# Self attentions of a two-layer Perceiver: probabilities turned by VectorE in 32x32 blocks, values computed once per tile with a column of ones, averages as 32x32 products on the diagonal of the array

## The chip, the cores and the metric

The kernel runs on one core of a Trainium2 chip. The metric is the device time of one execution in microseconds (us). The kernel before takes 555.93 us, the median of 3 runs (555.52 to 557.77).

## The reference, cut to what matters

The model takes 32 batches of 32 tokens with 128 features (1024 tokens) and a context of 257 keys per batch. Two layers follow each other; each is a cross attention, a self attention and a mixture of eight experts, and each adds to x. The two self attentions are what the change touches. Both have 16 heads of 8 features over the 32 tokens of a batch.

```python
# layer 0, on the normalised x
qkv = x @ w_qkv + b_qkv
qkv = qkv.reshape(b, n, 3, NUM_HEADS, HEAD_DIM)        # 16 heads of 8
q, k, v = jnp.transpose(qkv, (2, 0, 3, 1, 4))
attn = jax.nn.softmax(jnp.einsum('bhnd,bhmd->bhnm', q, k) * SCALE, axis=-1)
out = jnp.einsum('bhnm,bhmd->bhnd', attn, v)
out = jnp.transpose(out, (0, 2, 1, 3)).reshape(b, n, c) @ w_proj + b_proj
# layer 1: k, q, v = pattention(h, kK, kV), pattention(h, qK, qV), pattention(h, vK, vV);
# causal scores, softmax, average; o = pattention(o, pK, pV); x = o + x_in; then a last pattention
def pattention(x, K, V):
    a = jax.nn.softmax(scale * jnp.einsum('btc,nc->btn', x, K), axis=-1)
    return jnp.einsum('btn,nc->btc', a, V)
```

## The kernel before, in words

The program is written out by hand, one instruction stream for each engine, and semaphores order the engines: `eng.wait_ge(*nth(name, n))` waits, `.then_inc(sem(name), 1)` signals. Nothing reorders the instructions of an engine, apart from weight loads that TensorE may start ahead of an earlier product. The stages run one after the other: b (cross attention 0), **c (self attention 0)**, d (experts 0), e (cross attention 1), **f (self attention 1 with its pattention layers)**, g (experts 1). The 1024 tokens are 8 tiles of 128 tokens, in two groups `g` of four tiles `j`; a tile holds four batches `b` of 32 tokens, and a partition is a token or a feature. Group `g` owns the PSUM banks `group_bank(g, 0..3)`. The heads are taken as four quarters `a` (partitions 32a to 32a+31 of q and k) of four heads.

Both self attentions run the same functions with a stage letter `ph`:

- `pe_self_attention`, **scores** (L773): for each group 64 products of 32 rows by 32 columns by 128, quarter `a` into bank `a`. The keys stand apart by head (`k_heads`, L500, made by VectorE and GpSimd). In stage f a product with a causal mask goes ahead of them (L765).
- `dve_self_attention`: for each of the eight banks the maximum over 32 keys (`head_max`, L817) and the difference (`probs`, L818). ScalarE takes the exponential of each (L842).
- **values** (L784): ScalarE copies the turned input four times per tile (`v_in`, L534), TensorE makes 16 products of 128x128 for each group, VectorE masks them by head out of PSUM (`v_heads`, L823).
- GpSimd adds the probabilities of a head in halves (`pool_sums`, L527, L528), VectorE finishes the sums and inverts them (L828, L829), GpSimd spreads them over the features (`pool_inv_tok`, L544).
- TensorE **turns the probabilities** (L792, 16 transposes a group), ScalarE copies them out (`probsT`, L847); TensorE makes the **averages** (L801, 64 products a group with 128 rows, 32 columns and 32 moving columns) and turns the inverted sums (L807); VectorE multiplies both into `oT` (L832).
- In stage c ScalarE then adds the bias of the values (L1462), TensorE projects (L1060), VectorE adds to x (L1688), and the normalisation of stage d follows: statistics of both groups (`dve_layer_norm`), the power on GpSimd (`pool_rstd`, L490), `h` of both groups (`dve_normalise`, L744). In stage f the next step is the scores of the last projection (`fp_scores`, L1304).

A float32 product is two records on TensorE in the trace (one for a transpose and for the rounded float32 of the mask), and each record has a weight load beside it, on PEld.

Of the kernel before, what the change touches and what calls it, by code (L numbers as in the profile page):

```python
# [14 lines left out]
HG = 4  # L15
# [10 lines left out]
def perceiver(nc, io, out_d):  # L26
# [4 lines left out]
    with ctx:  # L31
        def sb(name, shape, dt=fp32):
# [9 lines left out]
                          (("inv", TILES, GROUPS), ("probsT", TILES, TILES))})  # L42
# [3 lines left out]
            "exp": {"b": TILES, "c": GROUPS, "f3": GROUPS, "f": GROUPS, "fp": GROUPS, "ff": TILES},  # L46
            "pT": {"b": TILES, "c": TILES, "f3": 3 * GROUPS, "f": TILES, "fp": GROUPS, "ff": TILES},
# [3 lines left out]
                          (("v_in", GROUPS), ("v", TILES), ("v_heads", TILES), ("k_heads", 1), ("k_heads_late", GROUPS), ("sums", GROUPS), ("shifted", GROUPS * HG), ("inv_tok", GROUPS),  # L51
                           ("inv_rows", GROUPS), ("oT", GROUPS), ("k_p", GROUPS), ("kT", GROUPS))})
        in_stages.update({
            "q_p": {st: GROUPS for st in "cef"}, "qT": {st: GROUPS for st in "cef"},
            "x_bias": {st: GROUPS for st in "bce"}, "obT": {st: GROUPS for st in "ce"}, "projected": {st: GROUPS for st in "ce"},
# [75 lines left out]
        head_sum = sb("head_sum", [P, GROUPS, HG, TPG * HPG])  # L131
        head_inv = sb("head_inv", [P, GROUPS, HG, TPG * HPG])
# [112 lines left out]
        def v_heads(g):  # L245
            return (r4 if g == 0 else r1)[:, TPG * 512:2 * TPG * 512].rearrange("p (j b n) -> p j b n", j=TPG, b=BPT)
# [4 lines left out]
        def probs_rows(g):  # L251
            return r3[:, g * 2048:(g + 1) * 2048].rearrange("p (m k) -> p m k", k=NQ)

        def quarter_sums(g):

            return aT[:, g * GW:(g + 1) * GW].rearrange("p (m k) -> p m k", k=NQ // 4)

        def v_in(g):

            return r6[:, g * 2048:(g + 1) * 2048].rearrange("p (j b n) -> p j b n", j=TPG, b=BPT)  # L260

        def probsT(g):
            return r6[:, g * 2048:(g + 1) * 2048].rearrange("p (j a n) -> p j a n", j=TPG, a=HG)
# [241 lines left out]
        def dve_k_heads(v, ph):  # L505

            v.wait_ge(*nth(ph + "_kT", 1))
            for j in range(2):
                i = keys_by_head(nc.vector, 0, j)
            i.then_inc(sem(ph + "_k_heads"), 1)  # L510

        def pool_k_heads(gp, ph):

            for g in range(GROUPS):
                gp.wait_ge(*nth(ph + "_kT", g + 1))
                for j in range(2 * (1 - g), TPG):
                    i = keys_by_head(nc.gpsimd, g, j)
                i.then_inc(sem(ph + "_k_heads_late"), 1)

        def pool_sums(gp, ph, g):  # L520

            gp.wait_ge(*nth(ph + "_exp", g + 1))
            if g:
                gp.wait_ge(*nth(ph + "_sums", g))
            each = probs_rows(g)
            half = h[:, :, :].rearrange("p t d -> p (t d)").rearrange("p (m k) -> p m k", k=NQ // 2)
            link(gp, "g", nc.gpsimd.tensor_tensor(half, each[:, :, 0:NQ // 2], each[:, :, NQ // 2:NQ], ALU.add))  # L527
            nc.gpsimd.tensor_tensor(quarter_sums(g), half[:, :, 0:NQ // 4], half[:, :, NQ // 4:NQ // 2], ALU.add).then_inc(sem(ph + "_sums"), 1)  # L528

        def act_v_in(a_, ph, g, src, ready):  # L530
            a_.wait_ge(*nth(ready, g + 1))
            for j in range(TPG):
                tile = src[:, g * GW + j * P:g * GW + (j + 1) * P].rearrange("p (b k) -> p b k", b=BPT)
                i = nc.scalar.activation(v_in(g)[:, j, :, :].rearrange("p b (h k) -> p b h k", h=HPG),  # L534
                                         tile.unsqueeze(2).broadcast_to([P, BPT, HPG, NQ]), ACT.Copy)
            i.then_inc(sem(ph + "_v_in"), 1)

        def pool_inv_tok(gp, ph, g):

            gp.wait_ge(*nth(ph + "_sums", GROUPS))  # L540
            gp.wait_ge(*nth(ph + "_inv", g + 1))
            for j in range(TPG):
                dst = h[:, g * TPG + j, :].rearrange("p (a h d) -> p a h d", a=HG, h=HPG)
                i = nc.gpsimd.tensor_copy(dst, head_inv[:, g, :, j * HPG:(j + 1) * HPG].unsqueeze(3).broadcast_to([P, HG, HPG, HD]))  # L544
            i.then_inc(sem(ph + "_inv_tok"), 1)
# [18 lines left out]
        def _(gp):  # L564
# [62 lines left out]
            for g in range(GROUPS):  # L627
                pool_rstd(gp, "c", g, 1)
            for g in range(GROUPS):
                pool_add_row(gp, "c", g, bproj_row, ("c_w_loaded", 16 * 6))  # L630
# [4 lines left out]
            pool_k_heads(gp, "c")  # L635
            for g in range(GROUPS):
                pool_split_w1(gp, "d", g, g)
                pool_sums(gp, "c", g)
            for g in range(GROUPS):
                pool_inv_tok(gp, "c", g)  # L640
# [58 lines left out]
            for g in range(GROUPS):  # L699
                pool_sums(gp, "f", g)  # L700
            for e in range(2):
                pool_split_w1(gp, "g", e, e)
            for g in range(GROUPS):
                pool_inv_tok(gp, "f", g)
# [51 lines left out]
        def pe_self_attention(pe, ph, vw, causal_mask):  # L756

            for g in range(GROUPS):

                pe.wait_ge(*nth(ph + "_qT", g + 1))  # L760
                if causal_mask:
                    pe.wait_ge(sem("f_causal"), 1)
                    pe.wait_ge(*nth(ph + "_kT", g + 1))
                    for a in range(HG):
                        nc.tensor.matmul(group_bank(g, a)[:, :], ident_r[:, :].bitcast(fp32r), causal_r.bitcast(fp32r), start=True, stop=False)  # L765
                pe.wait_ge(*nth(ph + "_k_heads", 1))
                for j in range(TPG):
                    if j == 2 * (1 - g):
# [8 lines left out]
                i.then_inc(sem(ph + "_scores"), 1)  # L777
            for g in range(GROUPS):

                pe.wait_ge(*nth(ph + "_v_in", g + 1))  # L780
                pe.wait_ge(*nth(ph + "_shifted", HG * (g + 1)))
                for j in range(TPG):
                    for b in range(BPT):
                        i = nc.tensor.matmul(group_bank(g, j)[:, b * P:(b + 1) * P], v_in(g)[:, j, b, :], vw, start=True, stop=True)  # L784
                    i.then_inc(sem(ph + "_v"), 1)
            for g in range(GROUPS):

                pe.wait_ge(*nth(ph + "_v_heads", TPG * (g + 1)))
                pe.wait_ge(*nth(ph + "_exp", g + 1))
                for j in range(TPG):  # L790
                    for a in range(HG):
                        i = nc.tensor.transpose(group_bank(g, j)[:, a * P:(a + 1) * P], probs(g)[:, a, j, :], ident[:, :])  # L792
                    i.then_inc(sem(ph + "_pT"), 1)
            for g in range(GROUPS):

                for j in range(TPG):
                    pe.wait_ge(*nth(ph + "_probsT", g * TPG + TPG))
                    for b in range(BPT):
                        for a in range(HG):
                            at = j * P + b * NQ  # L800
                            i = nc.tensor.matmul(group_bank(g, 0)[a * NQ:(a + 1) * NQ, at:at + NQ],  # L801
# [1144 lines left out]
```

## Time and profile before

| what | us or share |
|---|---|
| time, median of 3 runs | 555.93 |
| profiled execution, its own time | 558.41 |
| its span (first to last instruction) | 556.7 |
| granted TensorE clock, mean | 0.928 of 2.4 GHz |
| TensorE busy / VectorE / ScalarE / GpSimd | 476.5 / 328.3 / 267.7 / 195.2 |
| share of the chain that ended last: TensorE / VectorE / "issue" / GpSimd / ScalarE | 58% / 15% / 9% / 9% / 7% |
| stage c, first score product to the addition to x | 58.2 to 88.2 |
| stage f, first score product to the scores of its projection | 400.3 to 428.4 |

Busy is the time that an engine works; the span holds 1.7 us less than the time of the same execution. The chain is followed back from the last instruction to whatever released each step; "issue" is time in which an engine waited for nothing that the profile shows.

### The profile page before, as it was taken

Reading aid. Unit: us, or ns where it says so; the run is one execution under the profiler, and the core shown is the slowest. Engines: PE = TensorE matmul, PEld = TensorE weight load, DVE = VectorE, ACT = ScalarE, POOL = GpSimd, SP = SyncE. Lnnn points to the kernel's source line nnn. Section 1 sums busy time; section 2 is a strip of 40 time slices with the busy share of each in tenths; the row PEclk is TensorE's granted clock in tenths of the full one; section 3 lists DMA queues with packets and bytes.
Section 4 is the critical chain, followed back from the end, with each engine's and each line's share of the span. In section 5 each row is a group of like instructions: output and inputs, shape, how many; then the busy total and the mean of one; then the engine's idle time right before and its main releaser. Section 6 shows DMA issues by size and latency. Waiting matters only on the chain.

```text
span 556.7 us, 13228 instructions
## 1 busy us (share of the span) xinstructions
PE 476.5 (86%) x4798; PEld 379.2 (68%) x4798; DVE 328.3 (59%) x1153; ACT 267.7 (48%) x708; POOL 195.2 (35%) x305
## 2 busy tenths in 40 slices
PE   4996694999999996699999999855877497999996
PEld 4863583899999996366666766543576376788885
DVE  4376666522122215579888889874394657655555
ACT  2563643444344432277777788726736180322220
POOL 4684752131111130355655565420453301112110
PEclk9999797798999999789999999987899697899999
DMA  9924000000111120011100130000000000012111
GB/s 242 275 61 132 23 2 2 1 26 13 39 38 38 38 94 2 0 40 40 41 30 11 38 96 1 2 1 0 1 3 22 1 0 1 1 29 57 28 38 38
DMA packets 30960, 21.50 MB, mean 39 GB/s; under 512 B 3824, under 2 KB 28864, under 8 KB 30912
## 3 DMA queue, kind: packets, MB, share of 16 engines
q1 hardware_dynamic: 30080, 20.47, 13.2%
q8 instruction: 30, 0.49, 0.4%
q10 hardware_dynamic: 832, 0.39, 0.3%
q14 instruction: 18, 0.15, 0.1%
HBM read 20.33 MB, written 0.52 MB: 37 GB/s over the span
## 4 chain that ended last, share of the span: by engine, by line
PE 58%; DVE 15%; issue 9%; POOL 9%; ACT 7%; DMA 1%; POOLq 0%; SPq 0%; DVEq 0%
PE bank L352 15%; PE bank L1095 10%; PE bank L1370 5%; POOL rstd L490 2%; ACT r L1513 2%; POOL r L662 2%; PE bank L1211 2%; PE bank L784 2%; DVE h L744 2%; ACT r L1547 2%; DVE r L818 1%; PE bank L1182 1%; DVE head_max L817 1%; DVE r L1784 1%; PE bank L954 1%
## 5 line engine op out<-in xcount | busy, mean ns | idle before, releaser
L352 PE MATMUL bank<-parts 128*128 128x512 f32 x384 | 100.3, 416 | 1.5 <-DVE r L1904 1.1
L352 PEld LDWEIGHTS bank<-parts 128*128 128x128 f32 x384 | 74.8, 201 | 20.8 <-DVE r L1904 4.8
L898 DVE SCALAR_TENSOR_TENSOR kT<-bank,w_token,kT 128x128 f32<-128x128 f32 x120 | 33.9, 344 | 62.8 <-PE bank L1095 52.6
L1477 ACT ACTIVATE r<-bank,b_now 128x512 f32<-128x512 f32 x64 | 43.3, 690 | 47.4 <-PE bank L352 47.3
L1513 ACT ACTIVATE r<-r,e_min 128x257 f32<-128x257 f32 x128 | 63.3, 498 | 4.8 <-DVE e_min L1784 4.6
L1095 PE MATMUL bank<-w,r 128*128 128x128 f32 x512 | 58.6, 275 | 0.0
L1095 PEld LDWEIGHTS bank<-w,r 128*128 128x128 f32 x512 | 58.1, 192 | 0.3
L554 POOL CAST parts<-w 128x512 fp32r<-128x512 f32 x16 | 9.8, 612 | 109.9 <-DMA w<-in_L_ffn_w 48.9
L1784 DVE CUSTOM_DVE_ANT_0 r<-bank,r 128x257 f32<-128x257 f32 x128 | 46.9, 421 | 2.1 <-PE bank L1198 1.0
L490 POOL TENSOR_TENSOR rstd<-var_eps,minus_half 128x4 f32<-128x4 f32 (+1 forms) x14 | 17.1, 1223 | 85.6 <-DVE var_eps L731 67.5
L1589 ACT ACTIVATE r<-bank 128x512 f32<-128x512 f32 x32 | 19.2, 599 | 50.8 <-PE bank L352 50.8
L662 POOL TENSOR_SCALAR r<-r 128x257 f32<-128x257 int32 x32 | 35.7, 1116 | 13.2 <-DMA r<-in_mask_Bx1x1xS_ik 13.2
L753 PE MATMUL bank<-ident,h 128*128 128x128 f32 x48 | 12.4, 408 | 28.7 <-DVE h L744 28.4
L1904 DVE TENSOR_TENSOR r<-bank,r 128x512 f32<-128x512 f32 x32 | 22.0, 691 | 23.6 <-ACT r L1589 23.5
L1211 PE MATMUL bank<-ident,r 128*128 128x128 f32 x256 | 34.5, 279 | 0.0
L753 PEld LDWEIGHTS bank<-ident,h 128*128 128x128 f32 x48 | 8.0, 204 | 32.6 <-DVE h L744 27.0
L1370 PEld LDWEIGHTS bank<-w,r 128*128 128x128 f32 x256 | 29.7, 192 | 0.6
L1370 PE MATMUL bank<-w,r 128*128 128x128 f32 x256 | 29.7, 275 | 0.0
L679 POOL TENSOR_TENSOR aT<-e_inv,same_q 128x128 f32<-128x128 f32 x32 | 12.8, 401 | 46.4 <-DVE e_inv L1791 46.4
L1211 PEld LDWEIGHTS bank<-ident,r 128*128 128x128 f32 x256 | 28.6, 143 | 0.4
L1182 PEld LDWEIGHTS bank<-w_e,r 128*128 128x128 f32 x128 | 17.0, 192 | 13.2 <-POOL r L666 11.1
L1793 DVE COPY r<-bank 128x512 f32<-128x512 f32 x32 | 21.7, 678 | 5.7 <-PE bank L1211 5.1
(330 smaller groups left out, 998.8 us busy)
## 6 DMA issues: line engine op xcount, KB each, us to landing
r<-in_mask_Bx1x1xS_ik SPq DMA_DIRECT2D x8, 514.0 KB, 3.8
r<-in_ctx SPq DMA_DIRECT2D x8, 512.0 KB, 7.1
w<-in_L_ffn_w SPq DMA_DIRECT2D x16, 256.0 KB, 2.9
r<-in_mask_BxSxS_ik SPq DMA_DIRECT2D x2, 514.0 KB, 6.5
w<-in_L_ffn_W SPq DMA_DIRECT2D x8, 128.0 KB, 2.3
w<-in_L_ffn_V SPq DMA_DIRECT2D x8, 128.0 KB, 2.3
w<-in_L_ffn_W_out SPq DMA_DIRECT2D x8, 128.0 KB, 2.1
x<-in_x SPq DMA_DIRECT2D x1, 512.0 KB, 5.1
```

The costliest lines, as they stand in the source:

```text
L352: i = nc.tensor.matmul(out, w1_part(slot, w)[:, cols_].bitcast(fp32r), gx(x_part(a), g).bitcast(fp32r), start=n == 0, stop=n == 2)
L490: nc.gpsimd.tensor_tensor(rstd[:, 0:n, sl], var_eps[:, 0:n, sl], mh, ALU.pow).then_inc(sem(ph + "_rstd"), 1)
L662: nc.gpsimd.tensor_scalar(e_keep[:, b, 0:NK], e_mask[slot][:, b, :], 0, 0.0, ALU.is_equal, ALU.is_equal)
L898: i = nc.vector.scalar_tensor_tensor(moe[:, t, :], bank[4 + g][:, j * P:(j + 1) * P], w_token[:, :, :].rearrange("p e t -> p (e t)")[:, ba ...
L1095: i = nc.tensor.matmul(bank[4 + g][:, j * P:(j + 1) * P], hidden(slot)[:, c, t * P:(t + 1) * P], w2[:, slot, c, :], start=c == 0, stop=c == 3)
L1182: i = nc.tensor.matmul(bank[4][:, c * D:(c + 1) * D], e_ctx[:, b, c * P:(c + 1) * P], w_e[:, 2, :], start=True, stop=True)
L1211: i = nc.tensor.transpose(bank[5 + c][:, g * P:(g + 1) * P], e_probs[b][:, g, c * P:(c + 1) * P], ident[:, :])
L1370: i = nc.tensor.matmul(bank[4 + g][:, j * P:(j + 1) * P], hidden(slot)[:, c, t * P:(t + 1) * P], w2[:, slot, c, :], start=c == 0, stop=c == 1)
L1477: nc.scalar.activation(hidden(slot)[:, c, g * GW:(g + 1) * GW], bank[n % 4][:, :], ACT.Gelu, bias=b1_now[:, slot, c:c + 1]).then_inc(sem(" ...
L1513: i = nc.scalar.activation(e_probs[b][:, g, :], e_probs[b][:, g, :], ACT.Exp, bias=e_min[:, n:n + 1], scale=-1.0, accum_out=e_sum[:, n:n + 1])
L1784: i = nc.vector.tensor_tensor_reduce(out=e_probs[b][:, g, :], in0=bank[g][:, 0:NK], in1=e_add[:, b, 0:NK], scale=1.0, scalar=3e38, op0=ALU ...
L1904: nc.vector.tensor_tensor(hidden(slot)[:, c, g * GW:(g + 1) * GW], bank[2 * (n % 2)][:, :], silu_b(n), ALU.mult).then_inc(sem("g_hidden"), 1)
```

## The change

In both self attentions:

- The **values** are made once for each tile (`pe_values`, 4 products of 128x128 for each group instead of 16) straight after keys and queries, with tokens in partitions; ScalarE copies them (`act_values`) into `v_heads` of 9 columns for each head, and GpSimd sets the ninth to one. The scores of a group now wait for that copy.
- VectorE makes the keys by head for two tiles of both groups instead of one. GpSimd does the rest, and it does them ahead of `pool_add_row`.
- The quarters 2 and 3 are copied out of PSUM by ScalarE and shifted by GpSimd (`pool_shift`), the quarters 0 and 1 as before by VectorE.
- VectorE **turns the probabilities** in blocks of 32x32 (`turn`, 128x512 at a time), in place of TensorE's transposes and ScalarE's copies.
- The **averages** are one product for each batch and head: 32 rows (keys) by 32 columns (queries) by 9 moving columns, at the four positions of the array's diagonal. That is 64 products for a group and quarter, 512 for a stage. The ninth column holds the sum, so GpSimd's sums, the spread and their transposes go.
- VectorE inverts and multiplies (`divided`), TensorE turns the result (4 transposes a group), ScalarE copies it with the bias.
- After stage c addition to x, statistics and normalisation now stand in one loop over the groups.

```diff
+        def pe_values(ph, g, k, src, vw):
+
+            for j in range(TPG):
+                t = g * TPG + j
+                i = nc.tensor.matmul(group_bank(g, k)[:, j * P:(j + 1) * P], src[:, t * P:(t + 1) * P], vw, start=True, stop=True)
+            i.then_inc(sem(ph + "_v"), 1)
+
+        def pe_self_attention(pe, ph, causal_mask):
+
+            def head_scores(g):
                 pe.wait_ge(*nth(ph + "_qT", g + 1))
+                pe.wait_ge(*nth(ph + "_kT", g + 1))
+                pe.wait_ge(*nth(ph + "_v_heads", g + 1))
...
+            def averages(g, a):
+
+                pe.wait_ge(*nth(ph + "_probsT", HG * g + PROBS_AT[a]))
+                for j in range(TPG):
+                    for h_ in range(HPG):
+                        at = (j % 2) * H * (HD + 1) + (a * HPG + h_) * (HD + 1)
+                        for b in range(BPT):
+                            rows = slice(b * NQ, (b + 1) * NQ)
+                            i = nc.tensor.matmul(group_bank(g, j // 2)[rows, at:at + HD + 1],
+                                                 probsT(g)[rows, a, (j * HPG + h_) * NQ:(j * HPG + h_ + 1) * NQ],
+                                                 v_heads(g)[rows, j, a * HPG + h_, :], start=True, stop=True, tile_position=(b * NQ, b * NQ))
+                if a == 3:
+                    i.then_inc(sem(ph + "_out"), 1)
+
+            for g in range(GROUPS):
+                head_scores(g)
+            for a in (0, 2, 1, 3):
+                averages(0, a)
+            averages(1, 0)
+            pe_transpose_group(pe, 0, h, 2, [(ph + "_o", 1)]).then_inc(sem(ph + "_o_p"), 1)
+            for a in (2, 1, 3):
+                averages(1, a)
+            pe_transpose_group(pe, 1, h, 2, [(ph + "_o", 2)]).then_inc(sem(ph + "_o_p"), 1)
...
+            def turn(g, a):
+                v.wait_ge(*nth(ph + "_exp", HG * g + PROBS_AT[a]))
+                nc.vector.transpose(probsT(g)[:, a, :], probs(g)[:, a, :, :].rearrange("p j n -> p (j n)")).then_inc(sem(ph + "_probsT"), 1)
...
+            most(0, 2)
+            most(0, 3)
+            shifted(0)
+            turn(0, 0)
+            turn(0, 2)
+            most(1, 2)
+            most(1, 3)
+            turn(0, 1)
+            turn(0, 3)
+            shifted(1)
+            for a in (0, 2, 1, 3):
+                turn(1, a)
+            for g in range(GROUPS):
+                divided(g)
...
                 nc.vector.tensor_tensor(gx(x, g), gx(x, g), group_bank(g, 2)[:, :].rearrange("p (j n) -> p j n", j=TPG), ALU.add).then_inc(sem("c_x"), 1)
-
-            v.wait_ge(*nth("c_x", GROUPS))
-            for g in range(GROUPS):
+                v.wait_ge(*nth("c_x", g + 1))
                 dve_layer_norm(v, "d", g, x, twice=True)
-            for g in range(GROUPS):
                 dve_normalise(v, "d", g, x, n=1)
```

TensorE's products in stage c, from the turned input to the projection, in the program before (`bank` is PSUM, `r` a shared buffer, here keys, probabilities or values by head; a row counts products):

```order
L753 MATMUL bank<-ident,h 128x128 x4
L1051 MATMUL bank<-hT,w_qkv 128x512
L1052 MATMUL bank<-hT,w_qkv 128x512
L773 MATMUL bank<-r,qT 32x128 x128
L784 MATMUL bank<-w_qkv,r 128x128 x32
L792 MATMUL bank<-ident,r 128x128 x32
L801 MATMUL bank<-r 32x32 x64
L807 MATMUL bank<-ident,h 128x128 x4
L801 MATMUL bank<-r 32x32 x64
L807 MATMUL bank<-ident,h 128x128 x4
L1060 MATMUL bank<-w_proj,oT 128x128 x8
```

and in the changed one, over the same stretch:

```order
L733 MATMUL bank<-ident,h 128x128 x4
L1062 MATMUL bank<-hT,w_qkv 128x512
L1063 MATMUL bank<-hT,w_qkv 128x512
L740 MATMUL bank<-w_qkv,hT 128x128 x4
L760 MATMUL bank<-r,qT 32x128 x128
L774 MATMUL bank<-r 32x9 x320
L733 MATMUL bank<-ident,h 128x128 x4
L774 MATMUL bank<-r 32x9 x192
L733 MATMUL bank<-ident,h 128x128 x4
L1070 MATMUL bank<-w_proj,oT 128x128 x8
```

Values stand ahead of the scores, the 32 transposes of probabilities are gone, and 512 products of 9 moving columns stand where 128 of 32 columns stood; the result of group 0 is turned behind the fifth of eight quarters.

VectorE at the end of stage c and the start of stage d, before (L721 and L728 are the statistics, `res` comes later):

```order
L832 TENSOR_TENSOR oT<-bank,aT 128x512 x2
L1688 TENSOR_TENSOR x<-x,bank 128x512 x2
L721 BN_STATS stats<-x 128x6 x4
L728 BN_AGGR mean_var<-stats 128x2 x4
L731 TENSOR_SCALAR var_eps<-mean_var 128x4
L734 TENSOR_SCALAR var_eps<-mean_var 128x4
L721 BN_STATS stats<-x 128x6 x4
L728 BN_AGGR mean_var<-stats 128x2 x4
L731 TENSOR_SCALAR var_eps<-mean_var 128x4
L734 TENSOR_SCALAR var_eps<-mean_var 128x4
L744 TENSOR_SCALAR h<-x,mean_var,rstd 128x128 x8
```

and after:

```order
L805 STREAM_TRANSPOSE r<-r 128x512 x4
L810 RECIPROCAL head_inv<-bank 128x32 x2
L816 TENSOR_TENSOR h<-bank,head_inv 128x256 x2
L810 RECIPROCAL head_inv<-bank 128x32 x2
L816 TENSOR_TENSOR h<-bank,head_inv 128x256 x2
L1696 TENSOR_TENSOR x<-x,bank 128x512
L701 BN_STATS stats<-x 128x6 x4
L708 BN_AGGR mean_var<-stats 128x2 x4
L711 TENSOR_SCALAR var_eps<-mean_var 128x4
L714 TENSOR_SCALAR var_eps<-mean_var 128x4
L724 TENSOR_SCALAR h<-x,mean_var,rstd 128x128 x4
L1696 TENSOR_TENSOR x<-x,bank 128x512
```

The division of both groups stands behind the last four turns, and the addition of group 1 (last row) behind the normalised `h` of group 0.

## Rows read from the trace of the kernel before

**Rows 1.** Page, parts 1 and 3: busy us and records; a DMA queue's packets, MB.

```profile
PE 476.5 (86%) x4798; PEld 379.2 (68%) x4798; DVE 328.3 (59%) x1153; ACT 267.7 (48%) x708; POOL 195.2 (35%) x305
...
q8 instruction: 30, 0.49, 0.4%
```

**Rows 2.** Timeline of TensorE, stage c: start, us, line, form, count, [idle before].

```profile
58.17 1.89 PE L773 MATMUL bank<-r,qT 32*32 32x128 f32 x128 [0.82 <-ACT qT L1399]
61.50 1.89 PE L773 MATMUL bank<-r,qT 32*32 32x128 f32 x128 [1.44 <-POOL r L500]
65.63 9.72 PE L784 MATMUL bank<-w_qkv,r 128*128 128x128 f32 x64 [2.24 <-DVE r L818]
...
78.77 1.30 PE L801 MATMUL bank<-r 128*32 128x32 f32 x128
80.00 0.65 PE L807 MATMUL bank<-ident,h 128*128 128x128 f32 x4
80.58 1.00 PE L801 MATMUL bank<-r 128*32 128x32 f32 x93
82.94 0.51 PE L801 MATMUL bank<-r 128*32 128x32 f32 x35 [1.35 <-issue]
```

**Rows 3.** Timeline of TensorE, stage f.

```profile
400.28 1.90 PE L773 MATMUL bank<-r,qT 32*32 32x128 f32 x128
...
422.83 0.61 PE L801 MATMUL bank<-r 128*32 128x32 f32 x47
424.36 0.90 PE L801 MATMUL bank<-r 128*32 128x32 f32 x81 [0.92 <-issue]
...
425.68 1.06 PE L1304 MATMUL bank<-w_aT,oT 128*128 128x128 f32 x8
```

**Rows 4.** DMA, 78 to 86 us: GB/s in 40 slices of 0.2 us; the queue's packets.

```profile
GB/s 0 0 0 0 0 0 0 0 0 0 0 0 82 0 0 0 0 0 0 0 0 0 0 0 0 0 0 0 0 82 0 0 0 0 0 0 0 0 0 0
...
q8 instruction: 2, 0.03, 1.5%
```

**Rows 5.** DMA, 421.6 to 425.6 us: GB/s in slices of 0.1 us.

```profile
GB/s 41 246 0 0 0 0 0 0 0 0 0 0 0 0 0 0 0 0 0 0 0 0 0 0 0 0 0 0 0 0 0 0 0 0 0 0 0 0 164 0
```

**Rows 6.** TensorE's windows in stage c: stretch, length, busy (records), granted clock.

```profile
78.80:79.00 0.20, 0.20 (x28) 1.00 0.00 0
79.00:79.50 0.50, 0.50 (x82) 1.00 0.00 0
```

**Rows 7.** Timeline of VectorE, stage c to stage d.

```profile
60.10 0.69 DVE L817 TENSOR_REDUCE head_max<-bank 128x16 f32<-128x512 f32 x1 [6.40 <-PE bank L773]
...
61.43 0.68 DVE L817 TENSOR_REDUCE head_max<-bank 128x16 f32<-128x512 f32 x1
...
86.59 0.69 DVE L1688 TENSOR_TENSOR x<-x,bank 128x512 f32<-128x512 f32 x1 [1.20 <-PE bank L1060]
...
88.21 0.87 DVE L721 BATCH_NORM_STATS2 stats<-x 128x6 f32<-128x128 f32 x4
...
91.54 1.11 DVE L744 TENSOR_SCALAR h<-x,mean_var,rstd 128x128 f32<-128x128 f32 x4 [0.31 <-POOL rstd L490]
93.15 1.11 DVE L744 TENSOR_SCALAR h<-x,mean_var,rstd 128x128 f32<-128x128 f32 x4 [0.50 <-POOL rstd L490]
94.79 0.43 DVE L858 CAST parts<-hT 128x512 fp32r<-128x512 f32 x1 [0.52 <-ACT hT L1399]
```

**Rows 8.** Groups of VectorE with shapes, 380 to 480 us: busy, mean ns.

```profile
L829 DVE RECIPROCAL head_inv<-head_sum 128x64 f32<-128x64 f32 x2 | 1.1, 554 | 0.1
...
L888 DVE TENSOR_TENSOR pick<-pick,top_p 128x64 f32<-128x64 f32 x2 | 0.4, 222 | 0.0
```

**Rows 9.** Windows of all engines: TensorE's busy us (records) first; 0.67 and 0.50 are PEclk.

```profile
432.00:443.00 11.00, 3.26 (x21) 2.67 (x21) 9.21 (x35) 0.89 (x2) 4.51 (x4) 0.67 0.01 1
...
92.80:95.60 2.80, 2.36 (x9) 1.57 (x9) 1.89 (x6) 0.90 (x2) 0.32 (x1) 0.50 0.00 0
```

**Rows 10.** Timeline of TensorE, stage d: four transposes in the second of those windows.

```profile
92.80 1.08 PE L753 MATMUL bank<-ident,h 128*128 128x128 f32 x4 [5.42 <-DVE h L744]
```

More of the change, by code:

```diff
@@ L515, in pool_k_heads @@
                 gp.wait_ge(*nth(ph + "_kT", g + 1))
-                for j in range(2 * (1 - g), TPG):
+                nc.gpsimd.memset(v_heads(g)[:, :, :, HD:HD + 1], 1.0)
+                for j in range(2, TPG):
                     i = keys_by_head(nc.gpsimd, g, j)
                 i.then_inc(sem(ph + "_k_heads_late"), 1)
[L520 to L545, printed above, removed]
+        MOST_AT, PROBS_AT = (3, 4, 1, 2), (1, 3, 2, 4)
@@ new lines, in scores_by_head, with head_most, pool_shift @@
+        def scores_by_head(g, a):
+            return probs(g)[:, a, :, :].rearrange("p j n -> p (j n)").rearrange("p (m k) -> p m k", k=NQ)
+        def head_most(g, a):
+            return head_max[:, g, a, :].unsqueeze(2).broadcast_to([P, TPG * HPG, NQ])
+        def pool_shift(gp, ph, g):
+            for a in (2, 3):
+                gp.wait_ge(*nth(ph + "_most", HG * g + MOST_AT[a]))
+                gp.wait_ge(*nth(ph + "_raw", 2 * g + a - 1))
+                nc.gpsimd.tensor_tensor(scores_by_head(g, a), scores_by_head(g, a), head_most(g, a), ALU.subtract).then_inc(sem(ph + "_shifted_late"), 1)
@@ L794, in pe_self_attention @@
-            for g in range(GROUPS):
[L796 to L801, printed above, removed]
-                                                 v_heads(g)[:, j, b, a * NQ:(a + 1) * NQ],
-                                                 probsT(g)[:, j, a, b * NQ:(b + 1) * NQ],
-                                                 start=True, stop=True, tile_position=(0, a * NQ))
-                pe.wait_ge(*nth(ph + "_inv_tok", g + 1))
-                for j in range(TPG):
-                    i = nc.tensor.transpose(group_bank(g, 1)[:, j * P:(j + 1) * P], h[:, g * TPG + j, :], ident[:, :])
-                i.then_inc(sem(ph + "_out"), 1)
@@ L1295, in _ @@
                 nc.tensor.matmul(group_bank(g, 0)[:, :], w_v[:, 1, :], gx(aT, g), start=True, stop=True).then_inc(sem("f_k_p"), 1)
-            for g in range(GROUPS):
-                pe.wait_ge(*nth("f_qT", g + 1))
-                pe.wait_ge(*nth("f_kT", g + 1))
-            pe_self_attention(pe, "f", w_v[:, 2, :], True)
+                pe.wait_ge(sem("f_vT"), g + 1)
+                pe_values("f", g, 1, oT, w_v[:, 2, :])
+            pe_self_attention(pe, "f", True)
             for g in range(GROUPS):
```

165 lines of the change are left out of this document (73 added, 92 removed).

## The prediction

> **What bounds the kernel now.** The first part of the page says that TensorE is busy for 476.5 of 556.7 us [rows 1], but that is an average over stages. In the two self attentions the work goes back and forth, so I read the timelines of TensorE and of VectorE there. In stage c the scores of group 0 end at 60.06, VectorE takes eight pairs of maximum and difference at 1.33 us each (the second maximum starts 1.33 behind the first), and values, transposes and averages follow until VectorE adds to x at 86.59 [rows 2, 7]. The reader is to see a hole in the second half of the averages. All 64 products of a group wait for the same semaphore value, and yet TensorE stops after 93 of 128 records for 1.35 us in c and after 47 for 0.92 in f; no engine is named as the releaser, only "issue" [rows 2, 3].
>
> The DMA views show what comes then. Queue q8 moves packets of 16 KB (0.49 MB in 30) [rows 1]. One starts in the slice 80.4 to 80.6, the next in 83.8 to 84.0, and these are all the traffic of that stretch [rows 4]; in f there is one in 421.7 to 421.8 and one in 425.4 to 425.5 [rows 5]. TensorE goes on at 82.94 and 424.36 [rows 2, 3]. So both times a packet starts, TensorE goes on 2.4 and 2.6 us later, and the next packet starts 1.0 and 1.1 us after that. My reading: TensorE's instructions come in blocks, and as it enters one it asks for the next but cannot have more than that in hand. From one entry to the next possible one is then 3.5 us in c and 3.7 in f; I take 3.6. How large is a block? 1.05 us ahead of the packet of 80.5 is 79.45, when 28 records and 0.45 of 0.50 us at 82 records, about 100 of 128, were through [rows 6]; the remaining 28, 4 transposes and 93 records up to the hole make 125. I take 128 records, which with as many weight loads are 256 instructions.
>
> The Trainium skill, "Runtime: NRT & Kernel Launch", section "Instruction fetch mechanics", says the same of the block, 16 KiB and 256 instructions, but gives TensorE a memory of eight such blocks and calls the crossing mostly hidden. The holes above speak against hidden; by that rule the time would be rival 1's.
>
> **The change part by part.**
>
> *Values.* Four products of 128x128 take 1.06 us, as the first of the projection's scores do [rows 3]. In c they fall into the 0.82 us in which TensorE waits for ScalarE ahead of the first score [rows 2], so the scores come 0.24 later and end at S = 58.17 + 1.89 + 0.24 = 60.3. In f no wait precedes them [rows 3]: S = 400.28 + 1.90 + 1.06 = 403.2. The copy of group 0's values lies behind group 1's keys and queries.
>
> *First turn.* VectorE takes two maxima (1.3), two pairs (2.65) and a turn. No transpose of VectorE is in the trace. Per partition it reads and writes 512 elements, as the cast of 0.43 and the maximum or addition of 0.69 do [rows 7]. I take 0.69; as bounds 0.43 and twice 0.69. With a handover the first averages start at S + 4.7: 65.0 in c and 407.9 in f. ScalarE's copies and GpSimd's shifts concern quarters 2 and 3 alone and lie beside VectorE's pairs; the exponential of quarter 0 has the second pair, 1.33, as its cover.
>
> *Averages.* 512 products a stage are 1024 records, eight blocks, where 256 records stood. At the pace of the old averages, 82 records in 0.5 us or 6.1 ns a record [rows 6], a quarter of 128 records would take 0.8 us. That is far below 3.6, so the supply binds. In c the block ends are counted from the old hole: 8 + 8 + 256 + 64 + 32 + 128 + 4 + 93 = 593 records from the first transposes to it. In the changed program the first quarter starts at record 8 + 8 + 16 + 256 = 288, so a block ends at 593 - 256 = 337, 49 records into the quarter. Seven more ends follow and 83 records are left. TensorE enters that block at 65.5; seven blocks are 25.2; the rest 0.9: the averages end at 91.6. In f the longer stream of c (688 records more, five blocks and 48) moves the end to 83 records into the first quarter. It is entered at 409.0, since the block is asked for in the scores of group 1 at about 405.4; plus 25.2 and 0.6 for the rest: 434.8. The other turns cost nothing: all VectorE's work to the eighth ends near S + 13 (eight turns, eight maxima, four differences), while TensorE is at its third block. Without that cover a turn would cost its 0.69.
>
> *Tail.* VectorE divides: two reciprocals of 128x32 (0.55 for 64 columns, so 0.35) and two products of 128x256 (between 0.22 for 64 and 0.69 for 512, so 0.42) [rows 7, 8], 1.6 with handovers. Four transposes take 0.65 [rows 2], the first four products behind 1.06. In c the addition comes at 91.6 + 1.6 + 0.65 + 1.06 = 94.9 for 86.59: +8.3. In f the projection's scores start at 434.8 + 1.6 + 0.65 = 437.05 for 425.68: +11.4. What is removed (values 9.72, transposes, masks, sums on GpSimd) all lay ahead of these two places and is in the difference already.
>
> *The loop after c.* Before, 94.26 - 86.59 = 7.67 lie between the first addition and the end of the second `h`, because the statistics of group 1 run while GpSimd takes the power for group 0 [rows 7]. Now each group takes addition 0.73 and, from statistics to `h`, 92.65 - 88.21 = 4.44, and group 1 is ready 1.06 after group 0, so it waits: 10.34, +2.7. Behind VectorE's wait for that power nothing else of it can start.
>
> *Clock.* TensorE will work 0.9 of each 3.6 us. Where it was busy for 3.26 of 11.0 us its mean granted clock was 0.67, so in part 1.2 GHz [rows 9]. At 0.50 four transposes took 1.08 for 0.65 [rows 10, 9]. If the clock is down in the tail, transposes cost 0.43 and products 0.70 more in c, in f also four transposes (0.4), four products (0.4) and another four (0.8) behind them: 3.8 in all, nothing if it is up. I take 2.4.
>
> Sum: 8.3 + 2.7 + 11.4 + 2.4 = +24.8. The profiled execution's own time is 558.41, so 583.2; the median of the runs lies 2.5 lower, 555.93: **580.7**.
>
> **The rivals.**
>
> 1. *The supply does not bind* (later blocks are asked for early enough). Then VectorE's turns end at S + 13.2, the first division at 14.8, and TensorE turns group 0 (0.65) and only then runs the last three quarters, 384 records in 2.9; division and transposes end at S + 20.6. c: addition at 82.0, -4.6 + 2.7 = -1.9; f: 423.8, -1.9. That is 552.1, **faster**. It holds below a block time of about 2.0 us, where 14 blocks give back the 22. Against it stand both holes; for it only that two holes are few. With turns of 1.38 it is lost too: 5.5 more in each stage. Chance 9%.
>
> 2. *The small products do not run side by side.* The old averages stand in the four column strips of the array and reach 6.1 ns a record [rows 6]; one after the other that is 24.4 ns. A quarter then takes 3.1, a stage 25.0 from the first quarter, and TensorE itself is the bound. The averages end at 90.0 and, with a turn of group 0 in between, 433.6: 1.6 and 1.2 less than above, 577.9. For it: four positions on the diagonal are not in the trace. Against it: the scores, 32 by 32 as well, take 1.89 for 128 records, 14.8 ns with both ends [rows 2]. The Trainium skill, "TensorE: Matmul & The Clock Gate", section "Wait — 56ns, not 53.3ns?", states that starts are never closer than about 25 ns; the 6.1 ns of this trace do not agree. Chance 8%.
>
> 3. *The asking overlaps*: if a second request runs while the first is under way, a block costs only the time from packet to going on, 2.5. Fourteen times 1.1 less: 565.3. The next packet 1.0 us after the hole speaks against it. Chance 12%.
>
> **The numbers.** My forecast has 71%, with 576 to 585 as its own range (blocks of 3.5 or 3.7: 1.4 either way; clock -2.4 or +1.4; turns -0.5 or +1.4). The range of 564 to 587 takes in rivals 2 and 3 and leaves out rival 1 and some tail. 0.5%, 2.8 us, is about what a measurement can tell from no change: of rival 1's 9 in 100, 6 are faster and 3 within that bound (a slower turn), the rest slower: 0.06, 0.03, 0.91.
>
> **What would show it.** TensorE's records of 9 columns stand in bursts of 128 with gaps of over 2 us that "issue" ends, about seven in each stage, and q8 has about 41 packets for 30 (1376 records more in the two stages, 10.75 blocks). VectorE's turns end some 17 us ahead of the last quarter. The addition of group 1 stands 5.2 behind that of group 0. I am wrong if the quarters follow each other without "issue", if the records are 25 ns apart without gaps, or if the gaps are shorter than 2 us.

## The result, and the profile after

The changed kernel takes 578.59 us, the median of 4 runs (576.33 to 580.64), beside 555.72 of before (553.25 to 557.77): 1.041 times as long, 95% interval 1.035 to 1.047. The profiled execution takes 580.64, its span is 578.9, its mean granted clock 0.881 for 0.928.

The page of the changed kernel: TensorE's busy time (to compare with [rows 1]), the queue that carries instructions (packets, MB, share), and the group of the averages' records (busy us, mean ns of one | idle time before them).

```profile
PE 481.7 (83%) x6174; PEld 385.1 (67%) x6174; DVE 326.0 (56%) x1153; ACT 255.9 (44%) x686; POOL 182.9 (32%) x289
q8 instruction: 41, 0.67, 0.5%
L774 PE MATMUL bank<-r 32*32 32x9 f32 x2048 | 30.2, 195 | 27.2 <-issue 24.5
```

TensorE is busy for 5 us more, and 24.5 us lie ahead of the averages' records for which the profile names no engine. Its timeline in stage c (start, us, ..., count, idle time and releaser) shows how they lie; [rows 2] is the same stretch of before:

```profile
63.41 2.88 PE L774 MATMUL bank<-r 32*32 32x9 f32 x178 [1.15 <-DVE r L805]
68.14 1.90 PE L774 MATMUL bank<-r 32*32 32x9 f32 x128 [1.84 <-issue]
...
76.16 1.89 PE L774 MATMUL bank<-r 32*32 32x9 f32 x128 [2.12 <-issue]
79.90 1.24 PE L774 MATMUL bank<-r 32*32 32x9 f32 x78 [1.84 <-issue]
...
82.11 0.82 PE L774 MATMUL bank<-r 32*32 32x9 f32 x46
83.63 1.89 PE L774 MATMUL bank<-r 32*32 32x9 f32 x128 [0.70 <-issue]
87.37 1.89 PE L774 MATMUL bank<-r 32*32 32x9 f32 x128 [1.84 <-issue]
91.11 1.29 PE L774 MATMUL bank<-r 32*32 32x9 f32 x82 [1.85 <-issue]
93.85 1.12 PE L733 MATMUL bank<-ident,h 128*128 128x128 f32 x4 [1.45 <-DVE h L816]
94.76 3.62 PE L1070 MATMUL bank<-w_proj,oT 128*128 128x128 f32 x16
```

The reader is to see bursts of 128 records (50 of the first row's 178 belong to the block before, and 78, four transposes and 46 are one burst too). They are 3.7 to 4.0 us apart from start to start. A burst lasts 1.9 us, or 3.0 with the transposes in it, and then TensorE stands still. The DMA view from 76 to 92 us, 40 slices of 0.4 us, has one packet for each:

```profile
GB/s 0 0 0 41 0 0 0 0 0 0 0 0 41 0 0 0 0 0 0 0 0 41 0 0 0 0 0 0 0 0 0 41 0 0 0 0 0 0 0 0
```

They start in the slices from 77.2, 80.8, 84.4 and 88.4; TensorE goes on at 79.90, 83.63, 87.37 and 91.11, 2.3 to 3.0 us behind each, and the next packet starts 0.8 to 1.4 behind that: the step of [rows 4], over and over. VectorE's timeline in c (beside [rows 7]) shows that the averages do not wait for VectorE:

```profile
68.87 2.48 DVE L805 STREAM_TRANSPOSE r<-r 128x512 f32<-128x512 f32 x4
...
92.44 0.57 DVE L810 RECIPROCAL head_inv<-bank 128x32 f32<-128x32 f32 x2 [13.62 <-PE bank L774]
...
96.78 0.69 DVE L1696 TENSOR_TENSOR x<-x,bank 128x512 f32<-128x512 f32 x1 [2.99 <-PE bank L1070]
...
101.87 0.68 DVE L1696 TENSOR_TENSOR x<-x,bank 128x512 f32<-128x512 f32 x1
...
105.90 1.11 DVE L724 TENSOR_SCALAR h<-x,mean_var,rstd 128x128 f32<-128x128 f32 x4 [1.76 <-POOL rstd L484]
```

The turns end at 71.35, 0.62 us each, 20 us ahead of the last records, and the addition of group 1 stands 5.1 behind that of group 0. In f ([rows 3] of before) it is the same:

```profile
415.26 0.90 PE L774 MATMUL bank<-r 32*32 32x9 f32 x87 [1.46 <-DVE r L805]
416.38 1.32 PE L774 MATMUL bank<-r 32*32 32x9 f32 x128 [0.22 <-issue]
420.39 1.89 PE L774 MATMUL bank<-r 32*32 32x9 f32 x128 [2.69 <-issue]
...
442.21 0.82 PE L774 MATMUL bank<-r 32*32 32x9 f32 x45 [1.57 <-issue]
...
445.40 3.24 PE L1313 MATMUL bank<-w_aT,oT 128*128 128x128 f32 x16
```

The windows of the two stretches of averages and of c's tail (stretch, length, busy TensorE, weight loads, VectorE, ScalarE, GpSimd, granted clock):

```profile
63.40:92.40 29.00, 16.59 (x1028) 15.36 (x1028) 9.21 (x17) 4.70 (x9) 8.61 (x10) 0.50 0.05 13
415.26:443.03 27.77, 15.54 (x1028) 14.33 (x1028) 9.20 (x17) 4.61 (x8) 5.71 (x6) 0.54 0.05 14
92.44:97.00 4.56, 3.15 (x15) 3.15 (x16) 1.54 (x5) 1.97 (x2) 0.00 (x0) 0.50 0.01 4
```

A stretch is 28 to 29 us, TensorE works in 16 of them, and the granted clock is at its lower level, 1.2 GHz, in c from the first average to the addition.

### The profile page after: what moved, and what is told of

It is laid out like the page before. It is cut to its first block, busy times and chain, and to the rows that moved or that the text cites. A ratio compares the mean times of both kernels' runs of the same rounds, so it can differ in the third digit from the quotient of the medians.

```text
span 578.9 us, 15936 instructions
## 1 busy us (share of the span) xinstructions
PE 481.7 (83%) x6174; PEld 385.1 (67%) x6174; DVE 326.0 (56%) x1153; ACT 255.9 (44%) x686; POOL 182.9 (32%) x289
## 4 chain that ended last, share of the span: by engine, by line
PE 59%; DVE 14%; issue 12%; POOL 7%; ACT 6%; DMA 1%; POOLq 0%; SPq 0%; DVEq 0%; ACTq 0%
PE bank L346 14%; PE bank L1105 10%; PE bank L774 5%; PE bank L1379 5%; ACT r L1520 2%; POOL r L644 2%; POOL rstd L484 2%; PE bank L1221 2%; PE bank L733 2%; ACT r L1554 1%; PE bank L1192 1%; DVE h L724 1%; DVE r L1789 1%; PE bank L965 1%; DVE stats L701 1%
## 5 line engine op out<-in xcount | busy, mean ns | idle before, releaser
L346 PE MATMUL bank<-parts 128*128 128x512 f32 x384 | 98.8, 412 | 1.5 <-DVE r L1909 1.1
L346 PEld LDWEIGHTS bank<-parts 128*128 128x128 f32 x384 | 73.5, 197 | 20.4 <-DVE r L1909 5.1
L774 PE MATMUL bank<-r 32*32 32x9 f32 x2048 | 30.2, 195 | 27.2 <-issue 24.5
L774 PEld LDWEIGHTS bank<-r 32*32 32x32 f32 x2048 | 28.3, 146 | 30.0 <-issue 26.8
L733 PE MATMUL bank<-ident,h 128*128 128x128 f32 x64 | 16.4, 405 | 31.7 <-DVE h L724 28.6
L733 PEld LDWEIGHTS bank<-ident,h 128*128 128x128 f32 x64 | 10.7, 202 | 35.0 <-DVE h L724 27.8
```

The costliest lines, as they stand in the source:

```text
L346: i = nc.tensor.matmul(out, w1_part(slot, w)[:, cols_].bitcast(fp32r), gx(x_part(a), g).bitcast(fp32r), start=n == 0, stop=n == 2)
L733: i = nc.tensor.transpose(group_bank(g, k)[:, j * P:(j + 1) * P], src[:, g * TPG + j, :], ident[:, :])
L774: i = nc.tensor.matmul(group_bank(g, j // 2)[rows, at:at + HD + 1], probsT(g)[rows, a, (j * HPG + h_) * NQ:(j * HPG + h_ + 1) * NQ], v_hea ...
```

## The experiments

Theory: TensorE's instructions arrive in blocks of 128 records, one every 3.6 us, and the averages need eight blocks a stage. Rivals: the small products themselves set the pace; or something that happens in time (a semaphore, a transfer) makes the holes.

**Where the holes stand.** In c the score products of tile 0 of group 0 stand twice:

```diff
-                for j in range(TPG):
+                for j in ([0] if ph == "c" and g == 0 else []) + list(range(TPG)):
```

> In stage c the 16 score products of tile 0 of group 0 stand twice: 32 more records in the stream ahead of the averages. If holes stand at fixed places of the stream, 128 records apart, each moves 32 records back: the first hole of c's averages from record 50 of a quarter to record 18, that in the scores of group 1 from 78 to 46 records, and the first of f's averages from 87 to 55. If the holes come from anything that happens in time (a transfer, a semaphore), they stay at their time. The total changes by less than 2 us.

Its TensorE timeline, the two places:

```profile
59.09 1.74 PE L760 MATMUL bank<-r,qT 32*32 32x128 f32 x110 [1.20 <-issue]
62.23 2.48 PE L774 MATMUL bank<-r 32*32 32x9 f32 x146 [1.40 <-DVE r L805]
66.56 1.89 PE L774 MATMUL bank<-r 32*32 32x9 f32 x128 [1.85 <-issue]
...
415.34 0.63 PE L774 MATMUL bank<-r 32*32 32x9 f32 x55 [1.17 <-DVE r L805]
```

The first hole in c that shows stands 146 records into the averages, 18 + 128, and the first of f 55 in, 350 us later. In the scores of group 1, 110 records follow the hole where 78 did, so it too comes 32 records earlier among the products; the 46 of the expectation was counted from the wrong side. The time of this single run is 580.64, as that of the first profile. The holes belong to places in the stream.

**The same products from a loop.**

```diff
-                for j in range(TPG):
+                with pe.Fori(0, TPG):
                     for h_ in range(HPG):
-                        at = (j % 2) * H * (HD + 1) + (a * HPG + h_) * (HD + 1)
+                        at = (a * HPG + h_) * (HD + 1)
...
+                i = nc.tensor.matmul(group_bank(g, 0)[0:NQ, a * HPG * (HD + 1):a * HPG * (HD + 1) + HD + 1], probsT(g)[0:NQ, a, 0:NQ],
+                                     v_heads(g)[0:NQ, 0, a * HPG, :], start=True, stop=True, tile_position=(0, 0))
```

> The products of a quarter become a hardware loop of four passes over the 16 products of tile 0, and one product more behind it; the division reads tile 0's averages for all four tiles (the averages of the other three tiles are left out). TensorE executes as many products of the same shape as the changed kernel, but the program holds 34 records a quarter for 128, about 2 blocks a stage for 8. If the supply of instructions sets the pace, the 2 us gaps that issue ends go, a stage falls to what VectorE needs (rival 1 of the prediction, 12 to 14 us less in each), and the time is 550 to 556. If the small products themselves set the pace (rival 2), the quarters stay as long and the time is 577 to 582. If a jump back asks for its block again, there are some 24 more requests and the time is over 590.

Measured: 563.79 us, 1.018 of before (1.013 to 1.022). Its queue, a quarter in its TensorE timeline, and the windows of its averages:

```profile
q8 instruction: 30, 0.49, 0.4%
```

```profile
64.44 2.33 PE L774 MATMUL bank<-r 32*32 32x9 f32 x127
66.64 0.27 PE L780 MATMUL bank<-r 32*32 32x9 f32 x2
66.75 2.29 PE L774 MATMUL bank<-r 32*32 32x9 f32 x128
...
80.56 0.25 PE L780 MATMUL bank<-r 32*32 32x9 f32 x2
```

```profile
62.33:82.20 19.87, 18.45 (x1044) 17.47 (x1044) 10.45 (x21) 4.62 (x8) 8.60 (x10) 0.50 0.06 15
409.12:427.90 18.78, 18.53 (x1044) 17.56 (x1044) 9.12 (x17) 4.53 (x8) 5.71 (x6) 0.53 0.05 16
```

The packets are 30 again and no "issue" is left ahead of the averages: those of c take 18.5 us for 29.0 (62.33 to 80.81; the window of c reaches past the last product), those of f 18.8 for 27.8. That is 19.5 less in the two stages. The medians are 14.8 apart; above the kernel before, measured beside each, the changed kernel is 22.9 and the loop 10.5 (553.32 for 555.72 of before), 12.4 less, and the profiled execution loses 5 between c and f (below). But the time stops 8 us above what was expected. TensorE is now busy all through, 2.2 us a quarter of 130 records, 17 ns a record at the clock of 0.50. About 0.25 of the 2.2 are the three jumps of a quarter: the first record of a pass starts 0.10 to 0.13 us behind the last of the pass before. So both are true: the supply sets the pace of the changed kernel, and behind it stands a second limit, the records' own, 1.9 us a quarter at this clock. The loop shows one thing more: TensorE is busy in 18.4 of these 18.5 us and the granted clock is 0.50 all the same. So the pauses are not what the lower level needs; what decides it was not tested.

**Four times the columns.**

```diff
-                            i = nc.tensor.matmul(group_bank(g, j // 2)[rows, at:at + HD + 1],
+                            i = nc.tensor.matmul(group_bank(g, j // 2)[rows, at:at + n],
...
-                                                 v_heads(g)[rows, j, a * HPG + h_, :], ...
+                                                 v_heads(g)[rows, j, first:first + 4, :].rearrange("p h d -> p (h d)"), ...
```

> Each product of the averages moves the 36 columns of four heads for the 9 of its own head, so columns are written that belong to other heads (the averages are wrong ones); the number of instructions is the same. If the supply sets the pace, four times the columns hide in the gaps: 578.6 within 2 us, or up to 3 us less if the busier TensorE is granted its higher clock ahead of the tail. If the array sets the pace, each stage becomes longer by several us, at four times the time of a product by some 20, and the total is over 590.

Measured: 583.03 us, 1.049 of before (1.043 to 1.055). Its timeline in c:

```profile
67.29 2.14 PE L776 MATMUL bank<-r 32*32 32x36 f32 x128 [1.59 <-issue]
71.03 2.15 PE L776 MATMUL bank<-r 32*32 32x36 f32 x128 [1.59 <-issue]
```

The bursts take 2.14 for 1.89 and start 3.74 apart as ever; the extra time comes out of the gap (1.59 for 1.84). From the first product to the last, c takes 28.9 us for 29.0, f 28.3 for 27.8. Neither the columns nor the array set the pace of the averages. The time missed the forecast of 578.6 within 2 us all the same: the other 4 us lie between the second `h` and f (300.5 for 295.4), where two executions of the changed kernel differ by as much (below); that the columns cause them was not shown.

**Half the instructions.** Probabilities and values become bfloat16 ahead of the averages:

```diff
-                    nc.scalar.activation(p, p, ACT.Exp, scale=HD ** -0.5).then_inc(sem(ph + "_exp"), 1)
+                    nc.scalar.activation(half(r6[...])..., p, ACT.Exp, scale=HD ** -0.5).then_inc(sem(ph + "_exp"), 1)
-                nc.vector.transpose(probsT(g)[:, a, :], probs(g)[:, a, :, :]...)
+                nc.vector.transpose(half(r3[...]), half(r6[...]))
```

> Probabilities and values are rounded to bfloat16 ahead of the averages, by the exponential and by ScalarE's copy; the turn moves 16-bit elements. A product is then one record and one weight load for two of each: 64 records a quarter, 4 blocks a stage for 8. Supply: four blocks of 3.7 us less in each stage, until VectorE's turns end as late as the supply; 13 to 15 us less a stage, in all 548 to 555. If the pace is set by the number of products and not by the instructions that carry them, or by their clock, the stages stay as long: 577 to 582. If it were the time of a record in the array, half the records would halve only the bursts of 1.9 us, 7 us a stage, and the time would be about 565.

Measured: 549.23 us (10 runs, 547.83 to 554.04), 0.9925 of before (0.989 to 0.996). Rows of TensorE in c, its last one in f, and the windows of the two stretches:

```profile
68.40 0.77 PE L777 MATMUL bank<-r 32*32 32x9 bf16 x78 [2.36 <-issue]
...
76.15 0.81 PE L777 MATMUL bank<-r 32*32 32x9 bf16 x82 [1.70 <-issue]
...
415.26 0.49 PE L777 MATMUL bank<-r 32*32 32x9 bf16 x45 [1.24 <-issue]
```

```profile
63.12:78.40 15.28, 6.25 (x516) 5.26 (x516) 10.41 (x21) 4.69 (x8) 8.59 (x10) 0.50 0.08 21
402.39:416.00 13.61, 6.28 (x516) 5.24 (x516) 9.24 (x18) 4.60 (x8) 5.70 (x6) 0.54 0.08 23
```

The windows hold 516 records for 1028, and they reach past the last product, which ends at 76.96 in c and 415.75 in f. From the first product to the last it is 13.8 us for 29.0 and 13.4 for 27.8: 3.8 and 3.6 us for each of the four blocks saved, though TensorE is busy in 6 of them only. Blocks start at 64.66, 68.40, 72.14 and 76.15, 3.7 to 4.0 us apart as in the changed kernel, though each now carries twice the products. That is the price of a block, measured by leaving it out; c gives it the more cleanly, since in f VectorE ends two of the waits (0.62 and 2.38 us). The run prices instructions only, since its factors have 16 bits.

**The loop ahead of d.** Both additions and statistics first again, then both normalisations:

```diff
-                v.wait_ge(*nth("c_x", g + 1))
-                dve_layer_norm(v, "d", g, x, twice=True)
-                dve_normalise(v, "d", g, x, n=1)
+            v.wait_ge(*nth("c_x", GROUPS))
+            for g in range(GROUPS):
+                dve_layer_norm(v, "d", g, x, twice=True)
+            for g in range(GROUPS):
+                dve_normalise(v, "d", g, x, n=1)
```

> The changed kernel with the one loop after stage c undone: both additions and statistics first, then both normalisations, as before the change. The prediction's term says that the loop costs 2.7 us, because group 1's statistics wait behind group 0's power; the changed kernel's trace has 10.2 us from the first addition to the end of the second h, where the separate loops had 7.7. So 578.6 falls by 2.5, to about 576. Rival: VectorE's wait is hidden by TensorE's wait for something else ahead of stage d; then the time stays within 0.5 us.

Measured: 577.6 us (6 runs, 575.85 to 582.66), 1.042 of before (1.037 to 1.048); beside 1.041 that is no difference which these runs resolve. VectorE's timeline does resolve it:

```profile
94.54 0.69 DVE L1696 TENSOR_TENSOR x<-x,bank 128x512 f32<-128x512 f32 x1 [2.99 <-PE bank L1070]
96.13 0.69 DVE L1696 TENSOR_TENSOR x<-x,bank 128x512 f32<-128x512 f32 x1 [0.90 <-PE bank L1070]
...
101.79 1.11 DVE L724 TENSOR_SCALAR h<-x,mean_var,rstd 128x128 f32<-128x128 f32 x4 [0.50 <-POOL rstd L484]
```

From the first addition to the end of the second `h` it is 8.36 us for 10.23: the loop costs 1.9, not 2.6, since at the lower clock group 1's addition comes 1.59 behind group 0's, for 0.89 in the kernel before. There it is this row, behind the 86.59 of [rows 7]:

```profile
87.48 0.69 DVE L1688 TENSOR_TENSOR x<-x,bank 128x512 f32<-128x512 f32 x1 [0.21 <-PE bank L1060]
```

**A quarter of the instructions, the same averages.** If the number of instructions is the cost, one product should carry the four blocks of a tile and head:

```diff
-                        for b in range(BPT):
-                            rows = slice(b * NQ, (b + 1) * NQ)
-                            i = nc.tensor.matmul(group_bank(g, j // 2)[rows, at:at + HD + 1],
...
+                        i = nc.tensor.matmul(to[:, :, h_, :], probsT(g)[:, a, (j * HPG + h_) * NQ:(j * HPG + h_ + 1) * NQ],
+                                             v_heads(g)[:, j * H + a * HPG + h_, :, :], start=True, stop=True, tile_position=(0, a * NQ))
...
+                i = nc.gpsimd.tensor_scalar(v_heads(g)[:, :, b, 0:HD], v_flat(g), bmask[:, b:b + 1], None, ALU.mult)
...
+                nc.scalar.activation(v_heads(g)[:, :, b, 0:HD], v_flat(g), ACT.Copy, scale=bmask[:, b:b + 1])
...
-            pe_transpose_group(pe, 1, h, 2, [(ph + "_o", 2)]).then_inc(sem(ph + "_o_p"), 1)
+                nc.vector.transpose(gx(oT, g), h[:, g * TPG:(g + 1) * TPG, :].rearrange("p j n -> p (j n)"))...
```

> The turned probabilities stay, but the four products of 32 rows for one tile and head become one of 128 rows: ScalarE and GpSimd spread the values into four copies, one for each block of rows and zero elsewhere, so a product has 128 rows and 36 columns and stands in one column strip of the array, and VectorE turns the divided averages into columns itself, in place of four transposes and ScalarE's copy. 64 products a group for 256: 128 records for 512, two blocks a stage for eight, and the same instructions as the averages of the kernel before. Supply: the gaps go but for one or two, VectorE's chain becomes the bound. From the changed kernel's rows: turns end at 71.4 in c, then division 1.6 and turn 0.7 for each group, ScalarE's bias 0.9, products 1.06, the second addition near 79 for 101.9, and about as much less in f: 23 less in c, 22 in f ahead of its projection, 535 to 545 in all, so below the kernel before too. Rival: the extra spreading of values on ScalarE and GpSimd holds up the shifts of quarters 2 and 3 and through them VectorE; then 545 to 555.

> As the run before it, and behind stage c the additions and statistics of both groups come ahead of both normalisations. VectorE no longer waits for the power of group 0 ahead of group 1's addition: 1.9 us less, which is what the loop was worth in the run with separate loops. Rival: group 1's addition is ready later than group 0's power is, and nothing changes.

Measured: 542.16 us, 0.978 of before (0.973 to 0.982), and with two loops 537.36 (6 runs, 534.95 to 543.66; 536.84 without the two above 543, which the ratio leaves out too), 0.968 (0.963 to 0.973): both below the kernel before. TensorE and VectorE of the second in c:

```profile
63.18 5.57 PE L789 MATMUL bank<-r 128*32 128x36 f32 x128 [1.14 <-DVE r L816]
69.39 4.04 PE L789 MATMUL bank<-r 128*32 128x36 f32 x128 [0.64 <-DVE r L816]
```

```profile
68.64 2.48 DVE L816 STREAM_TRANSPOSE r<-r 128x512 f32<-128x512 f32 x4
71.04 0.54 DVE L821 RECIPROCAL head_inv<-bank 128x32 f32<-128x32 f32 x2
...
77.65 0.69 DVE L1717 TENSOR_TENSOR x<-x,bank 128x512 f32<-128x512 f32 x1
```

No "issue" is left ahead of an average, and VectorE goes from the turns to the division without a pause. The second addition was forecast near 79; it came at 80.66 in the first of the two runs, where it waits for the normalised group 0, and at 77.65 in the second, for 101.87. Not all of the gain is supply: the granted clock is 1.00 from the second burst of averages on (69.39 to 73.40) and in the projection, where the changed kernel has 0.50. The second loop was forecast at 1.9 and gave about 5: the second `h` is turned at 82.89 for 85.87, which is 3.0; another 1.5 lies between the second `h` and f, where two executions of one kernel differ as much (below). The rival (GpSimd late) holds in one place: in f the scores of group 1 wait 2.4 us for GpSimd's keys, which stand behind its spreading. That was not tried otherwise.

**Twice the same.** Both kernels were profiled once more, unchanged.

> The kernel before, unchanged, profiled once more. In the compared traces the changed kernel gets 4.8 us back between the first products of stage d and the start of f: 24 products of L352 take 7.39 us in before at 124.6, where their usual time is 5.7, and the four of L1252 3.62 for 2.68. If that belongs to the kernel before, because its shorter pause leaves TensorE's clock at another point, the slow group of L352 at the same place, third in stage d, comes again. If it is a phase of the clock that differs between executions, it comes elsewhere or not at all. The holes of the old averages come at the same records, 93 in c and 47 in f, if blocks of instructions set them.

> The changed kernel, unchanged, profiled once more. If the low clock in the tails of the averages belongs to the kernel (TensorE stands still for half of every block), the transposes behind the last quarter take 1.1 us again for 0.65 and the projection's first four as long as in the first profile, and the first 24 products of L346 in stage d 8 us. If it is a phase that comes by chance, one of the two stages has its tail at the full clock. The holes come at the same records of each quarter, 50 in c and 87 in f.

The kernel before (555.86 us), then the changed kernel (586.33), rows of TensorE:

```profile
77.96 1.00 PE L801 MATMUL bank<-r 128*32 128x32 f32 x93
...
121.89 7.35 PE L352 MATMUL bank<-parts 128*128 128x512 f32 x24
...
420.22 0.61 PE L801 MATMUL bank<-r 128*32 128x32 f32 x47
```

```profile
63.06 0.91 PE L774 MATMUL bank<-r 32*32 32x9 f32 x50 [0.93 <-DVE r L805]
64.42 1.89 PE L774 MATMUL bank<-r 32*32 32x9 f32 x128 [0.45 <-issue]
...
136.26 7.35 PE L346 MATMUL bank<-parts 128*128 128x512 f32 x24
```

The holes come at 93, 47, 50 again (and at 87 in f of the changed kernel), and the changed kernel's tails are at the lower clock again (1.12 us for four transposes in both stages): those belong to the kernels. The slow third group of stage d comes in both executions of before (7.39 and 7.35) and in one of two of the changed kernel (5.74 and 7.35); over that group the granted clock is 0.77 where it is slow and 1.00 where it is not. From the transposes of the second `h` of d to the first product of f it is 300.1 and 300.3 us in before, 295.4 and 300.2 in the changed kernel, and 295.3 to 300.6 in the experiments, which change nothing there. So what the changed kernel won back in its first profile, 4.7 us, comes in some executions and not in others; in the group that was looked at it is the clock. What decides it stays open.

## Why the prediction was right, step by step

*Block and hole.* "A block ends ... 49 records into the quarter" was 50, "83 records into the first quarter" of f was 87, "about 41" packets were 41. The experiment with 32 more records, and the loop, show it. That the estimate of the block came out at 128 was luck in part: the 82 records of [rows 6] are all that lie in the window, and only 57 of them start in it. At 79.45 it was 78 that had started, not "about 100", and with these the same working gives 50 + 4 + 93 = 147. The Trainium skill, "Runtime: NRT & Kernel Launch", section "Instruction fetch mechanics", has the block of 256 instructions and the refill during work right; that the crossing is mostly hidden does not hold here, where it shows in 24.5 us.

*Block time.* 3.6 was the right size: seven blocks took 25.6 in c of the second profile (64.42 to 90.03), 25.8 in f (416.38 to 442.21), for 25.2. In the first profile of c single blocks reached 4.01. With this rival 3, at 2.5 a block, is out.

*First averages.* They came 1.6 us earlier than the 65.0 of the prediction, 0.7 of it since this execution reached c earlier (48.33 for 49.01); a turn took 0.62 to 0.65 for 0.69. It changed little, since the block decides.

*Pace of a record.* This term was mis-sized: "a quarter of 128 records would take 0.8 us" was 1.9 in a burst and 2.2 in the loop. The 6.1 ns came from the same count in a window; [rows 2] has 1.30 us for 128 of the old records, 10.2 ns, and the small ones take about that at the upper clock (0.90 us for the first 87 in f, clock 1.00). The rest, up to 14.8, is the lower clock, at which nearly all of the averages ran. The error was hidden behind 3.6, but it shows in three places. It added to the remainder of the last block (1.29 for 0.9). It put rival 1's 552.1 out of reach: with the gaps gone the time is 563.8. And it brought a sign that the prediction had named for being wrong, "if the gaps are shorter than 2 us": eleven of the fifteen gaps of the two stages are, 1.84 above all, since a burst of 1.9 leaves that much of 3.7. The sign was set with bursts of 0.8 in mind, and so did not tell what it was meant to tell; the experiments had to. The reason given against rival 2, 14.8 ns a record in the scores, was the better price, though the scores ran at clock 1.00.

*Tail.* Division 1.45 for 1.6. With c's start made equal, c's addition came at 97.5 for 94.9, of which the lower clock accounts for 1.2 (2.93 us from the transposes to the addition for 1.71) and blocks and remainder for the rest. In f, less the 8.0 by which f began later (402.48 for 394.45), averages ended at 435.0 for 434.8 and the projection's scores began at 437.4 for 437.05.

*Loop.* 10.23 for 10.34, so the sum was right; separate loops give back 1.9 of it, as the run showed.

*Clock.* 2.4 was taken of 3.8; the rows show the lower level in every part, 1.12 for four transposes and 3.24 to 3.62 for 16 products of the projection, for 0.65 and 2.05 in the kernel before. So the 3.8 was nearer than the 2.4; the rows do not give the sum by itself.

*Sum.* Of the span's +22.2, c and the loop brought +12.75 (first product of d's experts at 111.79 for 99.04), the stretch between d and f -4.7, f up to its exponentials +12.2 (448.28 for 428.04, less 8.0), what follows +2.0 (544.13 to 566.33 at the same products of g). The prediction had 11.0 + 11.4 + 2.4 and nothing in between. That the forecast lies so near owes 4.7 us to a stretch that it did not look at, and that is luck: the second executions of the two kernels, where it did not come, are 30.5 us apart (586.33 and 555.86), for a forecast of 24.8.

## What to carry to other kernels

Count instructions, not only columns: in the averages of these runs TensorE waits for its program where it would issue more than 128 float32 records in some 3.6 us. A product that is cut in four for the corners of the array costs four times the instructions. Putting zeros into the moving side gave the same averages with a quarter of them, and, with the turn behind the division and the two loops, about 40 us less than the cut form; the clock, which came back to its upper level, is a part of that. A hole that no engine releases, at the same record in two executions, is the sign to look for. And a count of records in a short window takes in those that began before it: a pace is better read from a whole burst.

## What the runs showed that was not expected

A record of 32x32 by 9 columns takes 14.8 ns in a burst at the lower clock (1.89 / 128) and with 36 columns 16.7 (2.14 / 128): the columns hardly count. A loop of 32 records is not fetched again: 30 packets, and 0.10 to 0.13 us from the last record of a pass to the first of the next. VectorE turns 128x512 elements of 16 bits no faster than of 32 (2.48 us for four in both). Products of 128 rows and 36 columns take 4.04 us for 128 records at the upper clock, 32 ns a record, for the 10.2 of the old averages. A quarter of them stands in one column strip of the array, where the old ones went round all four; whether going round the strips makes them faster was not tried.
